# Residual by TensorE, separate gate and up banks and another order of work in the opening of a transformer block

## The edit

ScalarE scales the input of each chunk by 1/FFN_SCALE, and TensorE puts it with a product by the identity into the bank where the down products then add up; ScalarE copies that sum back, scaled, to the residual in SBUF. The norm of the attention reads the bank, its epsilon scaled to match. Gates and ups of the first part lie in banks of their own, and the ups follow the gates without a wait for the silus; the gates of chunk 1 wait for the silus of chunk 0. Chunk 0 goes through ups, hidden and down products before the gates of chunk 1. The warming products read a constant of ones, without a memset, and there are 6, then 1 and 6 short ones, where there were 10 and 3 short ones. The first query and key products come ahead of the values, and step 0's scores ahead of chunk 1's attention transposes. The keys of pair 1 are copied by ScalarE, not VectorE. GpSimd scales all of the first three steps (VectorE scaled the third), before the low parts of two weights, and adds the bias one pair later. The transposes of steps 0 and 1 stand among the last value products.

```diff
-        b_in = [[bank[6][:, 0:CT], bank[7][:, 0:CT]], [bank[5][:, CT:], bank[5][:, 0:CT]]]
-        b_down = [[bank[6][:, CT:], bank[7][:, CT:]], [bank[6][:, CT:], bank[7][:, CT:]]]
+        b_in = [[bank[6][:, 0:CT], bank[6][:, CT:]], [bank[5][:, CT:], bank[5][:, 0:CT]]]
+        b_first_sum = [bank[7][:, 0:CT], bank[6][:, 0:CT]]
+        b_down = [bank[6][:, CT:], bank[7][:, CT:]]
         b_sum = [bank[6][:, 0:CT], bank[7][:, 0:CT]]
-        b_gu = [[bank[0], bank[1], bank[2], bank[3], bank[4], bank[5]],
-                [bank[0], bank[1], bank[5], bank[2], bank[3], bank[4]]]
+        b_gu = [[bank[0], bank[1], bank[5]], [bank[2], bank[3], bank[4]]]
...
+        def gate_bank(f, c, j):
+
+            return bank[j][:, c * CT:(c + 1) * CT] if f == 0 else b_gu[c][j][:, 0:CT]
+
+        def up_bank(f, c, j):
+            return bank[HJ + j][:, c * CT:(c + 1) * CT] if f == 0 else b_gu[c][j][:, CT:]
...
             pool.wait_ge(normed_ready[0], 2)
             pool.wait_ge(ffn_loaded[2], 16)
             pool.tensor_copy(wdown[:, :], wffn_i[:, 2 * HID:]).then_inc(down_weights_ready, 1)
+            factors(CHUNKS)
+
+            pool.wait_ge(normed_ready[0], CHUNKS + 1)
             pool.wait_ge(qk_loaded[0], 16)
             pool.tensor_copy(wqk_hi[:, pair_cols(1)], wqk[:, pair_cols(1)]).then_inc(first_wqk_hi_ready, 1)
             pool.wait_ge(first_wqk_hi_ready, 1)
             weights_rest(pair_cols(1))
-            for c in range(CHUNKS):
-                factors(CHUNKS + c)
+            factors(CHUNKS + 1)
 
             pool.wait_ge(normed_ready[0], 2 * CHUNKS)
             pool.wait_ge(xa_ready, 1)
             pool.tensor_copy(chunk(xa_hi, 0), chunk(xa_f, 0)).then_inc(first_xa_hi_ready, 1)
             pool.wait_ge(first_xa_hi_ready, 1)
             pool.tensor_tensor(chunk(xa_lo, 0), chunk(xa_f, 0), chunk(xa_hi, 0).bitcast(FP32), ALU.subtract).then_inc(first_xa_lo_ready, 1)
-            pool.wait_ge(xa_lo_ready, 1)
-            qk_weights_lo(1)
-            pool.wait_ge(wv_hi_ready, 1)
-            pool.tensor_tensor(wv_lo[:, :], wv[:, value_cols(1)], wv_hi[:, :].bitcast(FP32), ALU.subtract).then_inc(wv_lo_ready, 1)
 
             def normalise(s):
                 for h in range(2):
                         last = pool.tensor_scalar(cols, cols, stat(rrec, s, i, h), 1.0, ALU.mult, ALU.mult)
                     last.then_inc(probs_ready, 1)
 
-            for s in range(2):
+            for s in range(3):
                 normalise(s)
-            pool.wait_ge(bias_loaded, 16)
-            for c in range(CHUNKS):
-                pool.tensor_tensor(chunk(xres, c), chunk(xres, c), bout[:, :], ALU.add).then_inc(bias_added, 1)
+            qk_weights_lo(1)
+            pool.wait_ge(wv_hi_ready, 1)
+            pool.tensor_tensor(wv_lo[:, :], wv[:, value_cols(1)], wv_hi[:, :].bitcast(FP32), ALU.subtract).then_inc(wv_lo_ready, 1)
             for n in range(LAST):
                 for s in range(3 * n + 3, 3 * n + 6):
                     normalise(s)
+                if n == 1:
+                    pool.wait_ge(bias_loaded, 16)
+                    pool.wait_ge(input_sum_copied, CHUNKS)
+                    for c in range(CHUNKS):
+                        pool.tensor_tensor(chunk(xres, c), chunk(xres, c), bout[:, :], ALU.add).then_inc(bias_added, 1)
                 if n in (0, 2):
                     qk_weights({0: 2, 2: 3}[n])
             for c in range(CHUNKS):
...
+            def scaled_input(c):
+
+                act.wait_ge(x_loaded[c], 16)
+                act.activation(chunk(xs, c), chunk(xres, c), ACT.Copy, scale=1.0 / FFN_SCALE).then_inc(input_scaled, 1)
+
+            def copy_input_sum(c):
+
+                act.wait_ge(centred_ready, CHUNKS + c + 1)
+                act.activation(chunk(xres, c), b_first_sum[c], ACT.Copy, scale=FFN_SCALE).then_inc(input_sum_copied, 1)
+
+            scaled_input(0)
...
-            normed(CHUNKS)
             act.wait_ge(vectors_loaded, 16)
             attn_input(0)
-            normed(CHUNKS + 1)
-            early_v(0, b_o)
+            copy_input_sum(0)
             early_queries(0)
-            attn_input(1)
-            early_v(1, b_x)
-            early_queries(1)
+            qk_weights_hi(1)
             act.wait_ge(v_loaded[1], 16)
             act.activation(wv_hi[:, :], wv[:, value_cols(1)], ACT.Copy).then_inc(wv_hi_ready, 1)
-            for s in range(2):
-                exponentials(s, 0)
-                exponentials(s, 1)
+            normed(CHUNKS + 1)
+            copy_input_sum(1)
+            attn_input(1)
+            early_v(0, b_x)
+            exponentials(0, 0)
+            early_queries(1)
+            exponentials(0, 1)
+            early_v(1, b_o)
+            act.wait_ge(early_k_done, 3)
+            act.activation(k_sb[1][:, :], b_x[:, :], ACT.Copy).then_inc(pair_keys_ready, 1)
+            exponentials(1, 0)
+            exponentials(1, 1)
             act.wait_ge(early_q_done, 3)
-            act.activation(q_sb[1][:, :], b_x[:, :], ACT.Copy, scale=SM_SCALE).then_inc(early_q_ready, 1)
+            act.activation(q_sb[1][:, :], b_o[:, :], ACT.Copy, scale=SM_SCALE).then_inc(early_q_ready, 1)
             exponentials(2, 0)
+            copy_probs(0)
             exponentials(2, 1)
-            early_v(2, b_o)
-            early_v(3, b_x)
+            early_v(2, b_x)
+            copy_probs(1)
+            early_v(3, b_o)
+            copy_probs(2)
             for n in range(LAST):
-                for s in range(3 * n, 3 * n + 3):
-                    copy_probs(s)
+                if n > 0:
+                    for s in range(3 * n, 3 * n + 3):
+                        copy_probs(s)
                 exponentials(3 * n + 3, 0)
...
-            FFN_EPS, ATTN_EPS = (1.0, EPS), (1.0 + EPS, EPS * EPS)
+            FFN_EPS, ATTN_EPS = (1.0, EPS), (1.0 + EPS, (EPS / FFN_SCALE) ** 2)
 
             def hidden(m, j):
                 f, i = m // CHUNKS, chunk_of(m) * HJ + j
+                dve.wait_ge(silu_ready, HJ * m + j + 1)
                 if f == 0:
-
                     dve.wait_ge(ups_done, HJ * m + j + 1)
-                else:
-                    dve.wait_ge(silu_ready, HJ * m + j + 1)
-                dve.tensor_tensor(h_f[:, i, :], h_f[:, i, :], b_gu[f][i][:, CT:], ALU.mult).then_inc(hidden_ready, 1)
+                dve.tensor_tensor(h_f[:, i, :], h_f[:, i, :], up_bank(f, chunk_of(m), j), ALU.mult).then_inc(hidden_ready, 1)
...
             dve.wait_ge(x_loaded[0], 16)
             norm(0, FFN_EPS)
             normed(0)
             dve.wait_ge(x_loaded[1], 16)
             norm(1, FFN_EPS)
             input_lo(0)
-            normed(1)
             dve.wait_ge(ffn_loaded[1], 16)
             dve.tensor_copy(wffn[:, HID:2 * HID], wffn_i[:, HID:2 * HID]).then_inc(up_weights_ready, 1)
-            input_lo(1)
+            normed(1)
             for j in range(HJ):
                 hidden(0, j)
+            input_lo(1)
             a, b = CHUNKS, CHUNKS + 1
-            ffn_add(0)
+            dve.wait_ge(down_done, 1)
+            norm(a, ATTN_EPS)
             hidden(1, 0)
-            dve.wait_ge(ffn_added, 1)
-            stats(a)
+            normed(a)
+            normed_second(a)
             hidden(1, 1)
-            moments(a)
-            variances(a, ATTN_EPS)
             hidden(1, 2)
-            centred(a)
-            normed(a)
-            ffn_add(1)
-            dve.wait_ge(ffn_added, 2)
-            norm(b, ATTN_EPS)
+            dve.wait_ge(down_done, 2)
+            stats(b)
+            moments(b)
+            variances(b, ATTN_EPS)
+            early_keys(0)
+            centred(b)
             normed(b)
-
-            def second_split():
-                dve.wait_ge(xa_ready, 2)
-                dve.tensor_copy(chunk(xa_hi, 1), chunk(xa_f, 1)).then_inc(xa_hi_ready, 1)
-                dve.wait_ge(xa_hi_ready, 1)
-                dve.tensor_tensor(chunk(xa_lo, 1), chunk(xa_f, 1), chunk(xa_hi, 1).bitcast(FP32), ALU.subtract).then_inc(xa_lo_ready, 1)
-
-            def early_keys(c):
-                dve.wait_ge(early_k_done, c + 1)
-                dve.tensor_copy(chunk(k_sb[0], c), chunk(b_k0, c)).then_inc(early_k_ready, 1)
 
...
-            early_keys(0)
-            second_split()
-            early_keys(1)
             dve.wait_ge(mask_ready, 2)
             maxima(0, 0)
             maxima(0, 1)
+            second_split()
+            early_keys(1)
+            recips(0, 0)
+            recips(0, 1)
             maxima(1, 0)
-            recips(0, 0)
             maxima(1, 1)
-            recips(0, 1)
-            dve.wait_ge(early_k_done, 3)
-            dve.tensor_copy(k_sb[1][:, :], b_o[:, :]).then_inc(early_k_ready, 1)
             maxima(2, 0)
             recips(1, 0)
             maxima(2, 1)
             recips(1, 1)
+            copy_probs(0)
             recips(2, 0)
-            first_normalise(0)
             recips(2, 1)
-            first_normalise(1)
-            for n in range(LAST):
```

(203 more changed lines are left out.)

10 lines of the change are left out of this document (2 added, 8 removed).

## The computation

```python
# _layernorm, _silu: as usual; the int8-like weights are scaled by 1/127
def ffn(x):                                  # hidden size 384
    h = silu(x @ (w_gate / 127).T) * (x @ (w_up / 127).T)
    return h @ (w_down / 127).T
def attn(x):                                 # causal, 16 heads of 64
    xn = layernorm(x) * ln_gamma + ln_beta
    q, k, v = split(xn @ w_qkv.T)
    p = softmax(mask(q * 64 ** -0.5 @ k.T))
    return (p @ v) @ w_out.T + b_out
x = x + 0.5 * ffn(layernorm(x))
x = x + attn(layernorm(x))
x = x + 0.5 * ffn(layernorm(x))
```

## The kernel as it stood

| what | before |
|---|---|
| time, median of 3 runs | 104.33 us (104.25 to 104.56) |
| profiled execution, its own time | 104.29 us |
| its span, slowest core | 102.5 us |
| TensorE busy | 96.7 us (94%) |
| VectorE busy | 79.1 us (77%) |
| ScalarE busy | 72.9 us (71%) |
| GpSimd busy | 48.4 us (47%) |
| share of the chain that ended last | TensorE 80%, VectorE 12%, ScalarE 3% |
| granted TensorE clock, all cores | 0.999 to 1.000 |

### Profiler output for the unedited kernel

One profiled execution on the slowest core, in us unless ns is written; L12 is line 12 of the kernel. 1 busy time (PEld: TensorE's weight loads), 2 busy tenths in 40 slices (PEclk: granted clock), 3 DMA queues, 4 the chain that ended last, 5 costly groups with the idle time before them and its releaser, 6 DMA issues.

```text
span 102.5 us, 2796 instructions; the slowest of 8 cores (101.9 to 102.5 us)
## 1 busy us (share of the span) xinstructions
PE 96.7 (94%) x1039; PEld 76.2 (74%) x1039; DVE 79.1 (77%) x303; ACT 72.9 (71%) x218; POOL 48.4 (47%) x90
## 2 busy tenths in 40 slices
PE   5989989999999999999999999999999999999990
PEld 2378856542758898898889889879879896877880
DVE  1685585598996899879779978989989979278561
ACT  5336935769969759976976996797697698594430
POOL 5332225569709854920984681194087063522000
DMA  2898970000000000000000000000000000000003
GB/s 59 185 215 115 350 279 0 0 10 3 0 0 0 10 0 0 6 0 0 0 6 3 0 0 6 0 0 0 10 0 0 6 0 0 0 6 0 0 0 106
DMA packets 2318, 3.52 MB, mean 34 GB/s; under 512 B 384, under 2 KB 1408, under 8 KB 2304
## 3 DMA queue, kind: packets, MB, share of 16 engines
q1 hardware_dynamic: 2304, 3.34, 12.6%
HBM read 3.08 MB, written 0.26 MB: 33 GB/s over the span
## 4 chain that ended last, share of the span: by engine, by line
PE 80%; DVE 12%; ACT 3%; issue 1%; POOL 1%; DVEq 0%; ACTq 0%
PE bank L879 16%; PE bank L809 13%; PE bank L838 10%; PE bank L687 5%; PE bank L906 5%; PE bank L699 5%; PE bank L751 4%; PE bank L711 4%; PE bank L786 4%; PE bank L689 4%; PE bank L688 4%; DVE bank L565 3%; ACT prob L374 3%; PE bank L894 2%; PE bank L783 2%; DVE pt L576 2%
## 5 line engine op out<-in xcount | busy, mean ns | idle before, releaser
L296 POOL TENSOR_SCALAR prob<-prob,rrec 128x128 f32<-128x128 f32 (+3 forms) x62 | 32.0, 530 | 29.6 <-DVE rrec L571 27.9
L374 ACT ACTIVATE prob<-bank,negm 128x128 f32<-128x128 f32 (+2 forms) x64 | 33.2, 539 | 7.7 <-DVE negm L565 7.5
L565 DVE CUSTOM_DVE_ANT_0 bank<-bank,mask 128x128 f32<-128x128 f32 (+2 forms) x64 | 29.6, 514 | 0.6 <-PE bank L809 0.6
L879 PE MATMUL bank<-pt,v 128*64 128x128 f32 (+1 forms) x288 | 19.4, 287 | 0.1
L879 PEld LDWEIGHTS bank<-pt,v 128*64 128x64 f32 x288 | 16.1, 137 | 3.8 <-issue 2.6
L381 ACT ACTIVATE pt<-bank 128x384 f32<-128x384 f32 (+1 forms) x24 | 11.9, 536 | 5.0 <-PE bank L838 5.0
L576 DVE COPY pt<-bank 128x384 f32<-128x384 f32 (+1 forms) x24 | 13.3, 597 | 2.3 <-PE bank L838 1.9
L374 ACT ACTIVATION_READ_ACCUMULATOR prob<-bank,negm 128x1 f32 x64 | 13.9, 217 | 0.0
L838 PEld LDWEIGHTS bank<-ident,prob 64*128 64x128 f32 x320 | 10.9, 139 | 2.0 <-ACT prob L374 0.8
L838 PE MATMUL bank<-ident,prob 64*128 64x64 f32 x320 | 12.2, 226 | 0.0
L571 DVE RECIPROCAL rrec<-rsum 128x1 f32<-128x1 f32 (+1 forms) x48 | 7.7, 160 | 2.4 <-ACT prob L374 1.7
(11 more groups left out here) (89 smaller groups left out, 170.7 us busy)
## 6 DMA issues: line engine op xcount, KB each, us to landing
wqk<-w_qk SPq DMA_DIRECT2D x4, 256.0 KB, 7.7
wffn_i<-w_ffn SPq DMA_DIRECT2D x3, 192.0 KB, 4.6
wv<-w_v SPq DMA_DIRECT2D x2, 256.0 KB, 7.1
wo<-w_o SPq DMA_DIRECT2D x1, 512.0 KB, 7.3
xres<-x SPq DMA_DIRECT2D x2, 128.0 KB, 2.2
out<-xres SPq DMA_DIRECT2D x2, 128.0 KB, 1.9
bout<-b_out SPq DMA_DIRECT2D x1, 128.0 KB, 7.2
vec<-vectors SPq DMA_DIRECT2D x1, 1.0 KB, 4.4
```

What stands on the lines that cost most here:

```text
L296: last = pool.tensor_scalar(cols, cols, stat(rrec, s, i, h), 1.0, ALU.mult, ALU.mult)
L374: last = act.activation(prob[h][:, s % SLOTS, cols], b_s[s % SLOTS][h][:, cols], ACT.Exp, bias=stat(negm, s, i, h), scale=-1.0, accum_out= ...
L565: last = dve.tensor_tensor_reduce(tile, tile, mask[:, SEQ - P * (q + 1):], scale=-1.0, scalar=-MASKED, op0=ALU.add, op1=ALU.min, accum_out ...
L879: last = pe.matmul(into[half(h), dst], v_sb[:, g, kt, head * DH:(head + 1) * DH], turned.rearrange("p b q -> p (b q)"), start=start and kt ...
```

## Forecast, written ahead of the run

TensorE was taken as nearly always the chain from 26.14 us, waiting for others in the opening. Gains of 1.9 and 0.3 us, 2.2 together, less 0.8 given back, net 1.4: 102.9 us, 8 in 10 between 101.8 and 104.0.

## On the chip

Faster: a run takes 1.0% less time than it did.

| | before | after |
|---|---|---|
| time, median | 104.41 us (104.25 to 104.83, 8 runs) | 103.32 us (8 runs); 103.27 us (102.81 to 103.78) for seven of them |
| ratio | | 0.9896, 95% interval 0.9878 to 0.9913 |
| profiled execution, its own time | 104.29 us | 103.76 us |
| its span: slowest core | 102.5 us | 102.0 us |
| its span: the other seven | 101.9 to 102.4 us | 100.5 to 100.9 us |

In the last two rows the figures of before come from the runs beside the first experiments. The time of a run is 1.8 us more than its slowest core in both kernels. A typical core gains 1.4 us, the slowest 1.2 us, the time 1.1 us.

What follows compares the result with a forecast made beforehand.

Steps and rivals of the forecast that it cites:

- The attention transposes of chunk 0 come 1.9 us earlier.: Opening, chunk 0: attention transposes move from 14.47 us to near 12.5 us, the sum of 0.8, 0.42 and 0.7 us.
- early up products: Opening, chunk 0: ups no longer wait for the silus, so hidden products and down group start about 0.8 us earlier.
- the addition: Opening, chunk 0: VectorE's residual addition of 0.42 us leaves the path, since TensorE has put the residual into the bank.
- two hidden products of VectorE: Opening, chunk 0: two hidden products, about 0.36 us each, leave the path, counted as 0.7 us.
- What is won there reaches the end almost whole.: Behind the opening: TensorE is nearly always the chain from 26.14 us and stages are untouched, so earlier gains should last.
- The first transposes start 0.3 us earlier with less warming.: Start of the kernel: shorter warming lets the very first transposes start some 0.3 us earlier, making 2.2 us together.
- 0.8 us are given back, mostly as waits for ScalarE's copies.: Residual products on TensorE and waits for ScalarE's copies that free the score banks: 0.8 us lost for both.
- The side on which it would have been slower: Opening: TensorE's clock rises later, gates, ups and downs at half speed; costs 2 us or more, near 105 us; slower 0.07.

Runs made afterwards that it cites:

- the first experiments: Follow-up kernels, beginning with the changed kernel given the old order of the attention: 105.14 us, ratio 1.0053; the text does not say how many are meant.

## Looking back

### Why the prediction was right on the time, and where its steps missed

**The time.** 102.9 us was forecast, 1.4 us less than before, in a range of 101.8 to 104.0. The time fell from 104.41 to 103.32 us (ratio 0.9896, 0.9878 to 0.9913). The typical core, the middle of all cores' spans, gained 1.4 us (102.3 to 100.9 us), the slowest 1.2 us (102.7 to 101.5 us).

**The main cause** is TensorE's idle time in the opening, filled by the two halves of the change together and by neither alone. With the new feed-forward opening and the old order of the attention the typical core took 102.3 us, with the old opening and the new order 102.5 us, against 102.3 to 102.4 us before; with both, 100.9 us. The opening brings chunk 0 to the attention 1.5 us earlier (its transposes on core 0 at 13.02 us instead of 14.53 us) but chunk 1 hardly: its last down product ends at 14.3 us instead of 14.4 us, and its norm begins 0.5 us earlier (14.36 instead of 14.90 us), since no addition on VectorE stands in front of it. Only the new order gives TensorE work of chunk 0 alone, its first products, values and the scores of step 0, to do while chunk 1 is normed. Then TensorE is busy 13.87 of the 14 us from 14 to 28 us, where it was busy 12.87. The Trainium skill, "Perfetto Trace Analysis", section "Optimization Strategy", says that interleaving regimes in which different engines are the most contended may help; this case's trace agrees, with the 1.0 us between these two figures. The same counted from the first down product of chunk 0: with the new opening it starts about 1.1 us earlier (8.67 instead of 9.76 us, medians of eight cores), and from there to the end the changed kernel takes 92.1 us, the kernel before 92.5 us, and the new opening with the old order 93.5 us, which eats the whole head start. That run put the old order back on four engines at once, so which engine's order the gain needs is not shown.

**"The attention transposes of chunk 0 come 1.9 us earlier."** The forecast added 0.8 us from early up products, 0.42 us from the addition and 0.7 us from two hidden products of VectorE. For the data this came out: on core 0 the first half of the normed input was ready at 12.58 us instead of 14.48 us, 1.9 us earlier, though with other terms (the hidden products of chunk 0 began 1.1 us earlier, and 0.8 us were saved behind the down products, not 1.1). The transposes came only 1.5 us earlier, because TensorE's new order puts four down products of chunk 1 in front of them, which end at 13.02 us. The parts are real. With the ups waiting for the silus again, the typical core lost 0.6 us of the gain. With the residual added by VectorE again it lost 1.0 us, more than the 0.42 us of one addition, since the first hidden product of chunk 1, the copy of the first keys and the split of chunk 1 stand behind it on VectorE: TensorE waited 0.8, 0.2 and 0.4 us around them and was spared a product of 0.43 us. Such losses overlap and can't be added up as shares of the 1.4 us.

**"What is won there reaches the end almost whole."** This step failed as it was put. The forecast took the new order of the attention for a cost, extra copies on ScalarE, and the opening for the gain. With the old order all of the gain was lost, 1.4 us on the typical core: the scores of step 0 then stood behind chunk 1, and their maxima began at 20.84 us, as before (20.69 us), where the changed kernel has 17.06 us. Only behind the values of pair 0, from 28.7 us on, is it as the forecast said: 72.2 us to the end on core 0, 72.3 us before. Also needed, and not in the forecast at all: the eight down matmuls of chunk 1 (two of its three units) that run behind chunk 0's attention transposes. With the transposes behind all down products, the typical core took 102.1 us, 1.2 us more.

**"The first transposes start 0.3 us earlier with less warming."** Nothing of it reached the gates. Over the eight cores of each profiled execution the transposes start at 5.45 us instead of 5.70 us (medians), but the copy behind them, for which the gates wait, begins at 6.24 us, and at 6.21 us before. On core 0 the transposes start at 5.70 us, and 5.74 us before. Two things held them. The residual product that took the place of warming products kept TensorE 1.19 us on core 0, where the second one took 0.59 us, since it ran before TensorE was at its upper level. And on four of the eight cores (two before) ScalarE had its half of the normed input ready only at 5.8 to 6.0 us, because it casts the gate weights first and their load had landed at 5.0 to 5.2 us. The warming products stood 0.43 us apart there, which for 512 columns is 1.2 GHz. The Trainium skill, "TensorE: Matmul & The Clock Gate", section "Wait — 56ns, not 53.3ns?", states 426.7 ns for this distance at the lower clock; the trace agrees.

**"0.8 us are given back, mostly as waits for ScalarE's copies."** Not seen. ScalarE did get busier, 12.15 of 14 us instead of 10.61, but on none of the eight cores has the profile a wait of TensorE for it from 12 to 28 us. Only the second residual product, 0.43 us of TensorE, is there, and the 1.5 us above hold it already. So the number came close by luck: this overestimate cancels the 0.4 us and 0.3 us that the two terms above came out short (1.5 + 0 - 0 against 2.2 - 0.8), and the 1.5 us reach the end only with an order of work that the forecast counted as a cost.

**The side on which it would have been slower**, half speed in the gates and ups for want of warming, did not occur in the changed kernel's profile: on all eight cores the gate and up products stood 0.12 us apart, as before. The risk is real, though. With the old order of the attention behind the same opening, one core got its input at 3.51 us, TensorE stood idle 0.58 us before the residual product, and the gate products then came 0.21 us apart, half speed; this core was the slowest of its execution, 103.6 us. It is one of 24 cores in the three comparable profiled executions whose warming waits for the input (the changed kernel, this one, and the one whose ups wait for the silus). None of 24 cores did so where it doesn't wait (the kernel before, the old opening with the new order, the residual on VectorE). Others that stood idle 0.3 to 0.4 us there kept 0.12 us, so one core doesn't show that the wait is the cause.

**The slowest core** was not considered. The time is that of the slowest of eight, and a late load of the input or of the up weights reaches the end undiminished: in the changed kernel's profile one core waited for chunk 1 of the input until 6.49 us instead of 5.1 to 5.5 us and ended at 102.0 us, the others at 100.5 to 100.9 us. From its first down product to its end it took 92.15 us, the others 92.0 to 92.1 us. An extra load of 128 KB ahead of chunk 1 cost the changed kernel's typical core 0.7 us and the old one's 0.5 us. In the changed kernel 6 of 56 core spans lay over 0.5 us above the middle, in the old one 7 of 240. The opening goes with it: over all kernels without the extra load it is 38 of 360 with the new opening and 13 of 512 with the old one. Why late cores are more frequent is open. Two candidates were seen and not tested. The up weights are now cast from 6.7 us on, 7.2 us and later before, and with the old order of the attention behind the new opening three of eight cores waited for that load; but with the old opening and the new order two of eight did too. The other is the half speed after a late input, told above.

### What to carry to other kernels

When an engine's order is fixed and a pipeline has two chunks, bringing the first chunk forward is worth only what the bottleneck engine can do with that chunk alone; so look at what stands next in its order, and count idle time of the bottleneck from chunk to chunk, not the distance between two instructions. Equal stretches in two traces say nothing about an order when the work inside them differs. Before an instruction goes into an engine's fixed order, look at what stands behind it: an addition of 0.42 us cost 1.0 us. Read the gain on a typical core and on the slowest one apart: where the opening hangs on loads, a late load costs its whole delay.

### What the runs showed of the hardware that was not expected

- The granted clock of the opening's rows reads 1.00 throughout, while the warming products stand 0.43 us apart (the lower level, 1.2 GHz) and one of them lasts 0.63 us as a whole, where a product of the same 512 columns lasts 0.38 us at 14.7 us (kernel before, core 3). On one core of the new opening with the old attention the rows still read 1.00 while products of 256 columns stood 0.21 us apart until 9.4 us. In the first microseconds the spacing of products, not the granted clock, tells the level.
- From the first down product to the end a core's time is constant to 0.15 us among the eight cores of one execution (92.01 to 92.15 us after), although their spans differ by 1.5 us. Nearly all of the spread between cores comes from ahead of that product.
- Input loads of the same size and order landed at least 1.4 us apart on different cores of one execution (chunk 1 in use at 5.12 us on one core, and waited for until 6.49 us on another).
